# Order of routing products, projections, outputs and pairs on TensorE in a macaron block

**Profiler page.** How to read it: one execution, slowest core, us unless ns; L and a number is a source line. 1 busy time by engine, 2 the same in 40 slices (tenths; PEclk the granted TensorE clock), 3 DMA queues, 4 the chain that set the end, 5 groups by cost and what they waited for, 6 DMA issues and landing times.

```text
span 432.5 us, 9575 instructions
## 1 busy us (share of the span) xinstructions
PE 319.1 (74%) x2638; PEld 253.7 (59%) x2638; DVE 277.6 (64%) x1355; ACT 212.5 (49%) x583; POOL 136.1 (31%) x159
## 2 busy tenths in 40 slices
PE   5404999986778999935954780298897767799991
PEld 5404999976642788613344530277595656699890
DVE  4994683454759997898899609977386863411110
ACT  2722676345558765318501851136271552677660
POOL 2007725247700044400000000471050323777451
PEclk9999999887958999985895666589699978899997
DMA  6995304013600010130011002231012112321110
GB/s 219 309 310 162 106 23 132 20 39 107 176 12 1 8 33 28 37 97 1 2 45 53 3 0 65 80 111 38 0 35 60 44 50 75 110 85 54 39 33 18
DMA packets 29313, 30.48 MB, mean 70 GB/s; under 512 B 4048, under 2 KB 24784, under 8 KB 29008
## 3 DMA queue, kind: packets, MB, share of 16 engines
q1 hardware_dynamic: 24144, 17.28, 13.1%
q0 software_dynamic: 5120, 12.59, 9.8%
HBM read 17.27 MB, written 12.58 MB: 69 GB/s over the span
## 4 chain that ended last, share of the span: by engine, by line
PE 46%; DVE 28%; ACT 8%; issue 5%; DMA 4%; SPq 4%; DVEq 1%; POOL 1%; POOLq 0%; ACTq 0%
PE y_ps L632 19%; DVE state L1260 5%; DVE step_pf L1256 5%; PE h_ps L617 5%; PE h_ps L619 4%; PE h_ps L618 4%; ACT xn L738 3%; PE y_ps L628 3%; PE shared L683 3%; DMA x_rows<-xhl 2%; PE shared L522 2%; PE shared L670 2%; DVE fetched L1162 2%; SPq L360 2%; DVE stats L920 2%
## 5 line engine op out<-in xcount | busy, mean ns | idle before, releaser
L798 ACT ACTIVATE hT<-h_ps,b 128x128 f32<-128x128 f32 x368 | 105.3, 368 | 72.5 <-PE h_ps L619 70.6
L632 PE MATMUL y_ps<-w,hT 128*128 (+1 forms) x736 | 113.1, 300 | 0.8 <-ACT hT L798 0.8
L632 PEld LDWEIGHTS y_ps<-w,hT 128*128 128x128 f32 x736 | 95.0, 202 | 7.5 <-issue 1.0
L617 PE MATMUL h_ps<-xT,w 128*128 (+1 forms) x368 | 73.9, 231 | 9.3 <-ACT xT L788 5.1
L619 PE MATMUL h_ps<-xT,w 128*128 (+1 forms) x368 | 74.3, 232 | 0.0
L618 PE MATMUL h_ps<-xT,w 128*128 (+1 forms) x368 | 74.1, 232 | 0.0
L455 POOL DMA_INDIRECT fetched<-x_rows,from_row x32 | 30.5, 955 | 102.6 <-DMA x_rows<-xhl 92.6
L1260 DVE TENSOR_REDUCE state<-step_pf 128x16 f32<-128x48 f32 x256 | 51.3, 200 | 4.0
L1256 DVE TENSOR_TENSOR step_pf<-step_m,state 128x32 f32<-128x32 f32 x256 | 47.7, 186 | 4.7
L617 PEld LDWEIGHTS h_ps<-xT,w 128*128 (+1 forms) x368 | 38.4, 104 | 12.9 <-issue 7.1
L788 ACT ACTIVATE xT<-xT_ps 128x256 f16<-128x256 f16 x64 | 24.4, 385 | 39.9 <-PE xT_ps L601 19.1
(11 more groups left out here) (139 smaller groups left out, 523.6 us busy)
## 6 DMA issues: line engine op xcount, KB each, us to landing
x_rows<-x SPq DMA_DIRECT2D x16, 256.0 KB, 2.8
x_rows<-xhl SPq DMA_DIRECT2D x16, 256.0 KB, 2.4
x<-x_in SPq DMA_DIRECT2D x8, 256.0 KB, 4.8
step_pf<-w_in SPq DMA_DIRECT2D x1, 2048.0 KB, 11.7
w<-w_in SPq DMA_DIRECT2D x1, 2048.0 KB, 9.7
x<-new_rows SPq DMA_DIRECT2D x8, 256.0 KB, 4.1
fetched<-x_rows,from_row POOLq DMA_INDIRECT x32, 2.8
out_w<-out_w_in SPq DMA_DIRECT2D x1, 256.0 KB, 8.6
```

What stands on the lines that cost most here:

```text
L617: pe.matmul(o, high, x_high, start=True, stop=False)
L632: ins = pe.matmul(y_ps[i % 2][:, 0:D], hT[i % 2][:, c * P:(c + 1) * P], flat[:, bass.ds(e * F + c * D, D)], start=False, stop=(c == FC - 1))
L798: act.activation(hT[i % 2][:, c * P:(c + 1) * P], h_ps[i % 2][:, c * P:(c + 1) * P], ACT.Gelu, bias=b1[:, bass.ds(e * FC + c, 1)], scale=1 ...
```

**Timings so far.**

| | us |
|---|---|
| median of 3 runs | 438.23 (434.14 to 439.19) |
| profiled execution | 434.57, span of its records 432.5 |
| TensorE busy (PE) | 319.1 (74%) |
| VectorE busy (DVE) | 277.6 (64%) |
| ScalarE busy (ACT) | 212.5 (49%) |
| GpSimd busy (POOL) | 136.1 (31%) |

**Task.**

```
def ffn(x):                     # 8 experts, 128 -> 512 -> 128
    logits = x @ Wr + br
    idx = argmax(logits); gate = softmax(logits)[idx]
    return gate * (gelu(x @ W1[idx] + b1[idx]) @ W2[idx] + b2[idx])

def attn(u):                    # per step t, state of 2 x 64
    omega = clip(softplus(u @ W_omega.T + b_omega)); zeta = sigmoid(u @ W_zeta.T + b_zeta)
    A, S, d, F = omega**2, 1 / (1 + DT*DT*omega**2), 1 - zeta, u @ W_B.T + b_B
    z, y = d*(S*z - DT*A*S*y) + F_z, d*(DT*S*z + S*y) + F_y
    return [z, y] @ C.T + u @ D_mat.T

x = x + 0.5 * ffn(layernorm(x))
x = x + attn(layernorm(x))
x = x + 0.5 * ffn(layernorm(x))
```

**Modification.** In `ORDER`, `rank` of pass 2 comes ahead of the second projection and the first outputs of the second half; the outputs of steps 64 to 96 come after pair 10 instead of pair 7; `rank` of pass 3 comes ahead of pair 16, `inverse` of pass 3 after pair 18 instead of 19, and its `gate` before pair 17 instead of behind pair 22. On ScalarE the exponentials of pass 2 also come ahead of the projection. On VectorE the parts of the last gate are made between the sums of pairs 17 to 20 instead of behind pair 22.

```
-    ("logits", 2), ("rows", 2, 0, G4), ("proj", 1, 1), ("gate", 2), ("outputs", 1, 0), ("rank", 2), ("inverse", 2),
-    ("tiles", 2, 0, 2), ("slot_gates", 2), ("tiles", 2, 2, 3), ("outputs", 1, 1), ("tiles", 2, 3, 8),
-    ("outputs", 1, 2), ("tiles", 2, 8, LOGITS_AT), ("outputs", 1, 3), ("outputs", 1, 4), ("post", 1),
+    ("logits", 2), ("rows", 2, 0, G4), ("gate", 2), ("rank", 2), ("proj", 1, 1), ("outputs", 1, 0), ("inverse", 2),
+    ("tiles", 2, 0, 2), ("slot_gates", 2), ("tiles", 2, 2, 3), ("outputs", 1, 1), ("tiles", 2, 3, 11),
+    ("outputs", 1, 2), ("tiles", 2, 11, LOGITS_AT), ("outputs", 1, 3), ("outputs", 1, 4), ("post", 1),
     ("norm", 3, 0), ("norm", 3, 1), ("norm", 3, 2), ("norm", 3, 3), ("logits", 3), ("rows", 3, 0, 2),
-    ("tiles", 2, LOGITS_AT, LOGITS_AT + 1), ("tiles", 2, LOGITS_AT + 1, 17), ("rows", 3, 2, G4), ("rank", 3),
-    ("tiles", 2, 17, 20), ("inverse", 3),
-    ("tiles", 2, 20, NS), ("gate", 3), ("tiles", 3, 0, 1), ("slot_gates", 3), ("tiles", 3, 1, NS),
+    ("tiles", 2, LOGITS_AT, LOGITS_AT + 1), ("rank", 3), ("tiles", 2, LOGITS_AT + 1, 17), ("rows", 3, 2, G4),
+    ("gate", 3), ("tiles", 2, 17, 19), ("inverse", 3),
+    ("tiles", 2, 19, NS), ("slot_gates", 3), ("tiles", 3, 0, NS),
...
             advance(gates_3, 2)
-            run(copies(2, 17, NS), gates_3, slot_sums(3), copies(3, 0, NS))
+            run_beside(copies(2, 17, 21), gates_3, 4)
+            run(gates_3, copies(2, 21, NS), slot_sums(3), copies(3, 0, NS))
```

More of the change, by code:

```diff
@@ L1349, in _ @@
             run(place_3, copies(2, 16, 17), index(3))
-            advance(gates_3, 2)
-            run(copies(2, 17, NS), gates_3, slot_sums(3), copies(3, 0, NS))
+            run_beside(copies(2, 17, 21), gates_3, 4)
+            run(gates_3, copies(2, 21, NS), slot_sums(3), copies(3, 0, NS))
 def kernel(**inputs):
```

**Estimate beforehand.** VectorE was taken to set the pace from 245 us, TensorE's pairs of pass 3 from about 377. Terms 10.3 + 4 + 2.5 + 3 - 1 = 18.8, cut to 17: 438.2 - 17 = 421 us, range 413 to 430.

**Outcome.** Faster: a run takes 6.0% less time than it did.

The changed kernel takes 410.76 us (median of 4 runs, 409.94 to 411.26) against 437.88 us (4 runs, 434.14 to 439.19) for the kernel before: a ratio of 0.9396, 95% interval 0.9343 to 0.9448. The profiled execution took 410.37 us with a span of 407.6, against 434.57 and 432.5, so the two traces account for 24.9 us of the 27.1 us between the medians. The forecast was 421 us, 413 to 430: the direction held, the size didn't.

A forecast was written before the change was run, and what follows sets the result against it.

The forecast's parts named there:

- moving the last gate: Between passes 2 and 3: exponentials and parts done between earlier sums, no table switch at the seam, pass 3 starts 3 us sooner.
- less 1: Pairs of pass 2: the activation table switch and the gate's parts now delay them, priced at 1 us.
- the 1.5 us to be given back behind the counts: Pass 2: inverse products still stand behind the outputs chunk, which ends slightly later; about 1.5 us lost again.
- the 1.8 us held back from the sum: Whole sum: 18.8 us cut to 17, as gains on one engine rarely come through whole.
- The rank of pass 2: Counts of pass 2: rank products ahead of projections and chunk take off VectorE's 11.8 us wait; net 10.3 us.
- The outputs of steps 64 to 96 after pair 10: Pass 2: three pairs later TensorE doesn't wait for the scan and two pairs lie ready for VectorE; 4 us off.
- The rank of pass 3: Counts of pass 3: one pair less in front of the rank products saves about 2.5 of a 3.2 us wait.
- TensorE didn't become the limit: Rival, pass 2: low-clocked TensorE becomes the limit, VectorE's gain returns as waits, table switch costs full length; about 433 us.

**Why the prediction had the direction and missed the size.**

The main cause of the gain is the wait of VectorE for the token counts of pass 2. VectorE carries the recurrence, the routing and the sums of the pairs in one program order, and none of it went on while it waited; it stood idle 11.8 us at 247 to 259 us, because the small rank products stood on TensorE behind four projections and an outputs chunk of which they need nothing. With only that part put back, the kernel took 422.5 us instead of 410.8, 11.8 more, with a wait of 11.79 us back in the trace; with only that part made in the kernel before, it took 424.3 instead of 435.7, 11.4 less. A higher granted clock of TensorE later in the pass doesn't explain it: with the part put back the clock was 1.00 from 299 to 325 us, as in the changed kernel, and the whole 11.8 us were lost.

That wait was forecast. What failed was the price of moving the last gate, the softmax's exponentials and VectorE's work on them between the passes (3 us less 1, where about 5 were measured), the 1.5 us to be given back behind the counts, of which nothing came, and the 1.8 us held back from the sum, of which nothing came either.

The Trainium skill, page "Perfetto Trace Analysis", section "Optimization Strategy", advises for kernels with several regimes to look for the gaps of the engine that limits one, and for what makes their dependencies start sooner. This case's trace agrees: the gap of 11.8 us was the largest of VectorE there, and its dependency was ready to run 12.9 us before TensorE came to it (one-hot sum done at 245.9, products at 258.8).

Point by point:

- *The rank of pass 2: 11.8 less 1.5 given back.* The mechanism was right, the 1.5 wasn't there. I took it that the outputs chunk would end later and hold the inverse products back. It ended 2.0 us sooner (256.98 against 259.00), as the products ahead of it ran at the full clock and not at half, and the inverse products ran with no wait. VectorE took up their result only 2.3 us behind their end, so that a somewhat later end would have cost nothing there either.
- *The outputs of steps 64 to 96 after pair 10: 4.* Right in kind and, within some 1 us, in size. With the chunk put back after pair 7 the kernel took 414.6 us, 3.9 more (5.1 by its one trace), and VectorE's wait for the next pair was 6.67 us instead of 2.05.
- *The rank of pass 3: 2.5.* A little small: put back alone it cost 3.7 us (3.1 by its trace), with a wait of 3.28 us. The whole wait came back, not a part of it.
- *The last gate: 3 us won at the seam between pass 2 and pass 3, less 1 for the switch of ScalarE's function tables between pairs of pass 2.* This is the term most mis-sized. Put back alone the gate cost 5.7 us (416.4), of which 0.8 are two instructions of VectorE that the kernel before didn't have at the seam; that leaves about 4.9. The 3 was near: from the last sum of pass 2 to the first of pass 3 it was 8.06 us before and is 4.42, 3.6 less. The "less 1" had the wrong sign. I took it that the gate's work would delay the last six pairs of pass 2; from the sum of the pair ahead of them to the last sum it was 10.38 us with the gate put back and is 9.03 with it between them, 1.4 less. TensorE waited only 0.66 us for ScalarE behind the switch, and its granted clock in that stretch was 1.00, where it was 0.84 in the kernel before and with the gate put back. I had no term for the clock here. That it is the cause of the 1.4 us fits the products (2.07 us for eight with the gate put back, 1.16 in the changed kernel), but no run held it fixed.
- *The inverse products of pass 3 one pair earlier:* left out of my sum, and rightly, though by no argument of mine. It took away a wait of VectorE of 2.0 us, and the first sum behind it gained 2.6; put back alone it cost 0.2 (411.0 us), because TensorE's next pairs run on during VectorE's wait and the sums catch up.
- *The holding back: 18.8 cut to 17, as gains on one engine rarely come through whole.* Here they did. The five parts (rank of pass 2, outputs, rank of pass 3, gate and inverse of pass 3) put back singly cost 11.8, 3.9, 3.7, 5.7 and 0.2 us, 25.3 in all and 24.5 without the 0.8 us above, where the traces of the two kernels lie 24.9 apart. That the sums agree so closely is in part luck, as each cost is good to about 1 us: by the traces alone, from a point ahead of the parts, they come to 27.2 with the 0.8, against 24.4. Neither speaks for a loss. Only the kernel with the rank of pass 2 alone moved gave some back: its lead of 11.9 us at the counts was 10.2 at the last sum of pass 3. The waits of VectorE follow each other in time, so that they add up; the one for the row numbers, which was caught up, cost nothing to speak of. TensorE didn't become the limit: from 287 to 313 us its granted clock was 1.00, where the kernel before had 0.89 from 297 to 329.

By the starts of the same instructions in the two traces the changed kernel won 24.9 us, and the forecast took off 17. Of the 7.9 between them 1.6 lie at the rank of pass 2 (11.9 won), 0.4 at the outputs (4.4), 0.8 at the rank of pass 3 (3.3), 3.2 at the gate and the inverse of pass 3 taken together (5.2 against 2) and 1.8 in the holding back; 0.5 lay ahead of the change, and 0.4 was lost in pass 3. The last 2.5 us between 421 and 410.8 can't be put to any part of the change: the forecast started from a median of 438.2, the runs of that kernel lay between 434.1 and 439.2, and measured again it had medians of 436.3 and 435.7 us.

What stays open: how much of the 3.9 us of the outputs is the clock. The kernel with only the rank of pass 2 moved waited for the scan as long (3.30 us) and still had the full clock for the two products behind it, with VectorE's longest wait 5.8 us instead of 6.7; that puts the clock at about 1 us, an estimate from one profile each. How much of the gate's 4.9 us is the clock stays open too, as no run held it fixed.

**What to carry to other kernels.**

Where an engine that takes its work in program order waits for a small product of another, look at what stands ahead of the product in that engine's program, not at the product: if its inputs are long there, moving it ahead can be worth the whole wait (11.8 us here), and waits that follow one another on the same engine can add up. Whether a wait is worth its length is told by what the other engine does meanwhile: the 1.9 us wait for the row numbers cost 0.2, since TensorE ran on and had two pairs ready, while the waits for the counts cost all of their 11.8 and 3.3. At a seam between two phases, price the whole way to the first result of the next phase (8.06 us here, of which 3.6 went), and look at the granted clock of the stretch ahead of it as well: work put between the last pairs went with 1.4 us won there, not lost. And when a part is put back to price it, compare its instructions with those of the kernel before: here the put-back gate carried 0.8 us that had not been there.

**What the runs showed of the hardware.**

The granted clock didn't follow the length of one wait. After a wait of 3.30 us for the scan TensorE did the same two products in 2.08 us with the chunk put back after pair 7, and in 1.12 us in the kernel with only the rank of pass 2 moved. The granted clock was 0.50 at the start of the products in the first (292 to 293 us) and 1.00 in the second (293 to 294), and TensorE had been busy without a gap in the three us ahead of either wait. Why one fell sooner stays open. With the gate of pass 3 put back it waited only 1.84 us for a sum, and the eight products behind it took 2.07 us instead of the 1.16 of the pair ahead.

A switch of activation tables, an exponential and the switch back took 2.91 us in the changed kernel: two loads of 1.28 us, 0.31 of work, and gaps of some 0.02 us. The Trainium skill, page "ScalarE: Activation LUTs", section "What ACT_TABLE_LOAD costs", gives about 1283 ns for the load, which the trace confirms, and some 1380 ns of draining on top for every switch, which these rows don't show: each load was followed by its first function within 0.02 us. Here the measurement decides, and a switch cost 1.3 us.
